# Rests for GpSimd after each group of gathers, in the three layers of a graph network

## The chip, the cores and the metric

The kernel runs on one core of one Trainium2 chip. The metric is device microseconds (us) of one execution, taken as the median of several runs. Five engines work beside each other: TensorE (PE; its weight loads are PEld), VectorE (DVE), ScalarE (ACT), GpSimd (POOL) and SyncE (SP, which here only issues transfers). They meet by semaphores: an instruction adds to one when it is done, another engine waits until it has reached a value. A DMA adds 16 when it has landed.

## The reference

Four graph layers run over 6250 nodes of 128 features and 100,000 edges (sorted by destination). Cut to what matters:

```
h = relu(layernorm(x)); x = x + gelu(batchnorm(W_fuse [h, mean of h[src] by dst] + spectral filter of h))   # "layer 0"
h = relu(layernorm(x)); x = x + relu(segment_sum(sum_b coef[etype, b] * (h[src] @ W_b) * norm, dst) + bias) # "layer 1", relations
h = relu(layernorm(x)); x = x + transformer block whose attention is softmax over edges of
        leaky_relu(a_s[src] + a_d[dst]), messages h[src] * alpha, then a 512-wide feed-forward net          # "layer 2", attention
h = relu(layernorm(x)); x = x + relu(y10), y_{k+1} = 0.9 * A_norm y_k + 0.1 h, 10 steps                     # "layer 3", propagation
```

Self loops are added in layers 2 and 3. In all of them rows h[src] have to be fetched from HBM by index, 128 edges at a time.

## The kernel before

Edges are cut into 782 tiles of 128, nodes into 49 tiles of 128. A gather is one `indirect_dma_start` on GpSimd, which fetches the 128 source rows of one edge tile from a table in HBM into a slot on chip. GpSimd's queue is written out by hand, in program order, and so are the queues of the other engines; nothing is scheduled by a tool except the order of layer 3, which a plan sets (below).

- Layer 1 (`relations`): GpSimd gathers all 782 tiles into a ring of 32 slots (L949 to L956). Every eighth gather waits, from the 33rd on, until PE has used the tiles of the slots (`tile_used`). A semaphore of four, `node_part`, tells of landings, one for each batch of eight. DVE makes the matrix of a tile (L2399), PE multiplies (L1697), and PE waits for a batch of eight as a whole before its first tile (L1690). ACT and DVE make coefficients and spread results in between (L1180, L2371, PE's L1652).
- Layer 2 (`attention`): batches of 14 tiles, 56 in all. GpSimd gathers into three slots of a batch each (L964 to L971) and waits, before each half of seven, until the batch three earlier has been weighted (`rows_weighted`, DVE's L2521). Within a batch the work is a chain over DVE, PE and ACT: scans over segments (L2491 to L2498), PE's expansion of node values to edges (L1755), which DVE reduces for each half (L2502), exponents (L2508 to L2514), ACT's exponentials (L1276, L1277), weights by PE (L1822), DVE's weighting (L2521) and PE's sums (L1774). DVE and PE do residual, normalization and feed-forward work between.
- Layer 3 (`after_l2`): a dense part and a gathered part. The first 40 node tiles are computed from an adjacency matrix in fp8, loaded again in every step in pieces of 1 MB into a ring of four (SP's L734). They go in 10 chunks of 4 node tiles, each 49 x 2 = 98 matmuls of 512 columns (L1950), 980 in a step. When a chunk is complete PE adds to `chunk_made`; ACT copies the sums (L1438), and ten matmuls later PE turns them (L1962). The last 9 node tiles ("pooled") are summed over 145 gathered edge tiles, in 37 groups of four (the last has one), in a ring of five groups. GpSimd waits for the group's slot (`edge_used`) and then issues four gathers (L998 to L1006); DVE makes selection matrices (L2835, the "hots"); PE multiplies a group when its gathers have landed (L1980) and adds to `edge_used`. The gathers of a step start when all stores of the step before have landed (`y_out`, L996).

The order of layer 3 is a list of entries that are sorted by a due number, and each engine goes through it in that order (`plan`, L363 to L378). A step is 980 units long, one for each dense matmul. Group g of the edges is due at EDGE_LAG + EDGE_GAP * g = 64 + 20 g, its selection matrices 2.5 gaps earlier, and a pooled node tile with the last group that it needs. With 37 groups the last one stands at 784, so the final 196 matmuls of a step have no edges between them.

## Time and profile before

| | us |
|---|---|
| median of 3 runs | 6364.14 (6346.76 to 6377.13) |
| the profiled execution, as timed | 6340.74 |
| its span, first to last instruction | 6339.0 |
| layer 1, first gather to last edge product | about 717 to 1956 |
| layer 2, first gather to last weighting | about 1977 to 3387 |
| layer 3, first dense matmul to last | about 3476 to 6329 |
| busy: PE, DVE, ACT, POOL | 4586.7, 2607.1, 1020.4, 3186.3 |
| mean granted clock of TensorE | 0.847 of full speed |

The profile names an instruction by engine, line of the kernel, operation and tiles. Behind it stands in square brackets how long the engine had been idle and who ended that wait; "issue" means that the profile shows no releaser, "remote" that the semaphore's update was not found on an engine of this core. One execution is shown; matmuls are pipelined, and their ends are modelled. The granted clock is given as a share: 1.0 is 2.4 GHz, 0.5 is 1.2 GHz.

### The profile page before, as it was taken

Reading aid. Unit: us, or ns where it says so; the run is one execution under the profiler, and the core shown is the slowest. Engines: PE = TensorE matmul, PEld = TensorE weight load, DVE = VectorE, ACT = ScalarE, POOL = GpSimd, SP = SyncE. Lnnn points to the kernel's source line nnn. Section 1 sums busy time; section 2 is a strip of 40 time slices with the busy share of each in tenths; the row PEclk is TensorE's granted clock in tenths of the full one; section 3 lists DMA queues with packets and bytes.
Section 4 is the critical chain, followed back from the end, with each engine's and each line's share of the span. In section 5 each row is a group of like instructions: output and inputs, shape, how many; then the busy total and the mean of one; then the engine's idle time right before and its main releaser. Section 6 shows DMA issues by size and latency. Waiting matters only on the chain.

```text
span 6339.0 us, 68624 instructions
## 1 busy us (share of the span) xinstructions
PE 4586.7 (72%) x24174; PEld 2870.9 (45%) x24174; DVE 2607.1 (41%) x8500; ACT 1020.4 (16%) x2920; POOL 3186.3 (50%) x3205
## 2 busy tenths in 40 slices
PE   3767467887873444445545889888989789888988
PEld 2556355655653443444444434444434344444434
DVE  6778434444443454555667222222222222222222
ACT  4657311111110000011223000000000000000000
POOL 3454365565564555555550636354453636354453
PEclk8889678998886666667767999999999899999999
DMA  5222222222222222322221545454545445554544
GB/s 133 72 77 81 75 55 54 56 60 52 52 57 58 70 70 66 73 69 68 66 70 62 164 146 171 152 165 150 166 153 163 147 152 165 156 163 152 161 151 137
DMA packets 454494, 682.92 MB, mean 108 GB/s; under 512 B 89794, under 2 KB 235880, under 8 KB 454129
## 3 DMA queue, kind: packets, MB, share of 16 engines
q1 hardware_dynamic: 346116, 463.55, 23.3%
q0 software_dynamic: 101664, 211.69, 13.3%
q8 instruction: 198, 3.24, 0.2%
q10 hardware_dynamic: 6364, 3.20, 0.2%
q14 instruction: 152, 1.24, 0.1%
HBM read 595.40 MB, written 83.11 MB: 107 GB/s over the span
## 4 chain that ended last, share of the span: by engine, by line
PE 42%; another core or an unknown queue 26%; DVE 18%; issue 9%; ACT 3%; POOL 1%; DMA 1%; SPq 0%; DVEq 0%; ACTq 0%; POOLq 0%
PE ps L1950 26%; PE ps L1697 5%; DVE E L2399 3%; PE pt L1980 3%; DVE B L2479 2%; PE pt L2043 1%; DVE arena L2521 1%; DVE O L2975 1%; PE ps L1774 1%; PE pt L1665 1%; POOL A L1038 1%; PE ps L1962 1%; PE ps L2034 1%; DVE scores L2971 1%
## 5 line engine op out<-in xcount | busy, mean ns | idle before, releaser
L1950 PE MATMUL ps<-arena,E 128*128 128x512 fp8e4 x4900 | 1141.1, 387 | 85.4 <-issue 54.6
L1950 PE MATMUL ps<-arena,A 128*128 128x512 fp8e4 x4900 | 1130.4, 385 | 42.3 <-issue 41.2
L1003 POOL DMA_INDIRECT arena<-table,src_i x725 | 695.3, 959 | 793.5 <-DMA table<-E 415.4
L968 POOL DMA_INDIRECT E<-gat_table,src_i x782 | 758.1, 969 | 645.5 <-DVE arena L2521 374.6
L1003 POOL DMA_INDIRECT arena<-x_spill,src_i x725 | 695.5, 959 | 742.3 <-DMA x_spill<-A 353.6
L953 POOL DMA_INDIRECT arena<-table,src_i x782 | 740.8, 947 | 588.6 <-issue 221.2
L1697 PE MATMUL ps<-E,arena 128*128 128x352 f32 (+22 forms) x2932 | 772.5, 416 | 257.4 <-DVE E L2399 172.0
L1950 PEld LDWEIGHTS ps<-arena,E 128*128 128x128 f16 x4900 | 486.1, 99 | 651.3 <-issue 145.7
L1950 PEld LDWEIGHTS ps<-arena,A 128*128 128x128 f16 x4900 | 485.3, 99 | 598.8 <-issue 85.6
L1697 PEld LDWEIGHTS ps<-E,arena 128*128 128x128 f32 x2932 | 507.9, 208 | 454.0 <-DVE E L2399 209.1
L2847 DVE SCALAR_TENSOR_TENSOR C<-ps,sc_b,scores 128x128 f32<-128x128 f32 x400 | 112.6, 344 | 1124.0 <-PE ps L1962 903.5
L2399 DVE SCALAR_TENSOR_TENSOR E<-arena,pt 128x512 f32<-128x512 bf16 (+5 forms) x782 | 480.3, 674 | 162.8 <-remote 76.7
L1774 PE MATMUL ps<-arena,B 128*128 128x144 f32 x2244 | 504.4, 372 | 58.6 <-issue 58.0
L1774 PEld LDWEIGHTS ps<-arena,B 128*128 128x128 f32 x2244 | 409.4, 247 | 78.6 <-issue 76.2
L1038 POOL DMA_INDIRECT A<-first_rows,src_i x145 | 274.6, 1894 | 261.8 <-PE pt L2018 167.1
L2043 PE MATMUL pt<-arena,E 128*128 128x258 f16 x1960 | 317.7, 284 | 40.7 <-issue 30.5
L1507 ACT ACTIVATE E<-ps 128x490 fp8e4<-128x490 f32 (+1 forms) x520 | 306.8, 596 | 201.5 <-PE ps L2034 106.8
L2975 DVE TENSOR_SCALAR O<-arena 128x245 bf16<-128x245 bf16 x1040 | 243.4, 316 | 134.3 <-remote 76.5
L2860 DVE SCALAR_TENSOR_TENSOR scores<-pt,sc_b,scores 128x128 f32<-128x128 f32 x90 | 31.6, 351 | 647.1 <-PE pt L1980 372.6
L1822 PE MATMUL pt<-ident,E 128*128 128x128 f32 x56 | 23.1, 413 | 372.7 <-ACT E L1237 306.6
L1438 ACT ACTIVATE O<-ps 128x512 f32<-128x512 f32 x100 | 59.6, 596 | 1441.1 <-remote 757.6
L2034 PE MATMUL ps<-O,scores 128*128 128x245 bf16 x1040 | 204.6, 280 | 61.2 <-ACT E L1507 39.6
(351 smaller groups left out, 4873.8 us busy)
## 6 DMA issues: line engine op xcount, KB each, us to landing
arena<-adj SPq DMA_DIRECT2D x200, 1024.0 KB
arena<-adj SPq DMA_DIRECT2D x100, 1088.0 KB
adj<-E SPq DMA_DIRECT2D x40, 784.0 KB
O<-dst_rows SPq DMA_DIRECT2D x112, 224.0 KB
arena<-table,src_i POOLq DMA_INDIRECT x1507
x_spill<-A SPq DMA_DIRECT2D x50, 256.0 KB
E<-gat_table,src_i POOLq DMA_INDIRECT x782
E<-in_etype SPq DMA_DIRECT2D x781, 16.0 KB
```

The lines of the kernel that those rows point to most:

```text
L953: pool.indirect_dma_start(out=rows_ring[:, k % RING, :], out_offset=None, in_=table, in_offset=bass.IndirectOffsetOnAxis(ap=src_i[:, k:k + ...
L968: pool.indirect_dma_start(out=att_rows[:, b % 3 * AB + at, :], out_offset=None, in_=gat_table, in_offset=bass.IndirectOffsetOnAxis(ap=src_ ...
L1003: pool.indirect_dma_start(out=y_rows[:, g % ERING, k, :], out_offset=None, in_=(table, x_spill)[half], in_offset=bass.IndirectOffsetOnAxis ...
L1038: pool.indirect_dma_start(out=rows0[:, x % (2 * EG0), :], out_offset=None, in_=first_rows, in_offset=bass.IndirectOffsetOnAxis(ap=src_i[:, ...
L1507: act.activation(made[:, i % MADE, :, 2 * BD * q:2 * BD * q + w], ps[pair % 4][:, 0:w * NT].rearrange("p (d j) -> p j d", j=NT), ACT.Copy, ...
L1697: mm = pe.matmul(ps[m % 4][:, (lo - WD * m) * BASES:(hi - WD * m) * BASES], rows_ring[:, k % RING, :], m_ring[:, k % MS, lo - first_dst(k) ...
L1774: mm = pe.matmul(ps[i % 2][:, 0:WL2], edge_hot[:, (2 * b + half) % 3, k % AH, i % 2 * P:(i % 2 + 1) * P], weighted_rows[:, b % 2, k, :], s ...
L1950: mm = pe.matmul(chunk_banks[n % 2][:, 0:len(some) * P], y[:, i, h * D:(h + 1) * D], adj_ring[:, piece % ADJ_RING, 0:len(some), at:at + P] ...
L2034: pe.matmul(ps[pair % 4][:, h * BW:(h + 1) * BW], hot_src[:, g % SRC, :], hot_code[:, g % HOT, 0:BW], start=True, stop=True).then_inc(sem( ...
L2043: mm = pe.matmul(bank0_of(m)[:, 0:2 * LO], made[:, m % MADE, j, :], y16[:, j, :], start=(j == 0), stop=(j == NT - 1))
L2399: dve.scalar_tensor_tensor(m_ring[:, k % MS, w, :], bc(iota_h[:, w], BASES), dst_rel[:, k:k + 1], row_bc(made_c[:, c % 2, at, :], w.stop - ...
L2975: dve.tensor_scalar(hot_code[:, g % HOT, 0:BW], iota_w[:, 0:BW], slot_c[:, g // P, g % P:g % P + 1], None, ALU.is_equal).then_inc(sem("hot ...
```

## The change

Three waits are added to GpSimd's queue, and one number of the plan is changed.

- Layer 1: behind every fourth gather GpSimd waits until these gathers have landed.
- Layer 2: the same behind gathers 5, 10 and 14 of a batch of 14.
- Layer 3: the same behind every group, so behind four gathers (one in the last group).
- EDGE_GAP goes from 20 to 25: the edge groups stand 25 units apart, the last at 964 of 980.

```diff
-TURN_LAG, STORE_LAG, EDGE_LAG, EDGE_GAP = 10, 26, 64, 20
+TURN_LAG, STORE_LAG, EDGE_LAG, EDGE_GAP = 10, 26, 64, 25
...
+LANDED, LANDED_AT = 4, (4, 9, 13)
...                                          # relations(), behind gather k
                     ).then_inc(node_part[q % RGROUPS], 16)
+                    if k % LANDED == LANDED - 1:
+                        pool.wait_ge(node_part[q % RGROUPS], 16 * (q // RGROUPS * CB + k % CB + 1))
...                                          # attention(), behind gather `at` of batch b
                     ).then_inc(sem(f"rest_in{b % 3}" if at else f"first_in{b % 3}"), 16)
+                    if at in LANDED_AT:
+                        pool.wait_ge(sem(f"rest_in{b % 3}"), 16 * (b // 3 * (AB - 1) + at))
...                                          # after_l2(), behind the gathers of group g
                                     ).then_inc(y_in[g % ERING], 16)
+                                pool.wait_ge(y_in[g % ERING], y_in_before[g % ERING] + (2 * pairs + half) * row_loads[g % ERING]
+                                             + 16 * sum(group_size(q) for q in range(g % ERING, g + 1, ERING)))
```

In GpSimd's queue at the start of layer 1 (arena is the ring of rows, table the HBM table; x31 means 31 more alike) there stood, before:

```order
L953 DMA arena<-table,src_i 128x128 [waits x1_done,aggT,table1]
L953 DMA arena<-table,src_i 128x128 x31
L953 DMA arena<-table,src_i 128x128 [waits tile_used]
L953 DMA arena<-table,src_i 128x128 x7
```

and now:

```order
L954 DMA arena<-table,src_i 128x128 [waits x1_done,aggT,table1]
L954 DMA arena<-table,src_i 128x128 x3
L954 DMA arena<-table,src_i 128x128 [waits node_part0]
L954 DMA arena<-table,src_i 128x128 x3
L954 DMA arena<-table,src_i 128x128 [waits node_part0]
```

The gathers are the same and stand in the same order; each fourth is followed by a wait for `node_part`, and no more than four can be on their way. Layers 2 and 3 read alike, with the semaphores of the batch and of the group.

In PE's queue at the end of a step of layer 3 (L1950 and L1957 are the dense matmuls, of this step with E and of the next with A; L1980 and L1987 the products of edge groups; L1962 and L1969 the turns of a chunk) there stood, before:

```order
L1980 MATMUL pt<-arena,weight_e 128x256 x4
L1950 MATMUL ps<-arena,E 128x512 x20
L1980 MATMUL pt<-arena,rows 128x256
L1950 MATMUL ps<-arena,E 128x512 x10
L1962 MATMUL ps<-ident,O 128x128 x4
L1950 MATMUL ps<-arena,E 128x512 x98
L1962 MATMUL ps<-ident,O 128x128 x4
L1950 MATMUL ps<-arena,E 128x512 x86
L1950 MATMUL ps<-arena,A 128x512 x12
```

and now:

```order
L1987 MATMUL pt<-arena,weight_e 128x256 x4
L1957 MATMUL ps<-arena,E 128x512 x26
L1987 MATMUL pt<-arena,rows 128x256
L1957 MATMUL ps<-arena,E 128x512 x14
L1957 MATMUL ps<-arena,A 128x512 x12
L1969 MATMUL ps<-ident,O 128x128 x4
```

The last edge group moved from 194 dense matmuls before the end of its step to 14 before it. The number of instructions on PE, DVE and ACT is what it was.

## Rows read from the trace of the kernel before

**Rows 1.** The page: the chain's shares by engine, and the gathers of layer 3.
```profile
PE 42%; another core or an unknown queue 26%; DVE 18%; issue 9%; ACT 3%; POOL 1%; DMA 1%; SPq 0%; DVEq 0%; ACTq 0%; POOLq 0%
...
L1003 POOL DMA_INDIRECT arena<-table,src_i x725 | 695.3, 959 | 793.5 <-DMA table<-E 415.4
...
L953 POOL DMA_INDIRECT arena<-table,src_i x782 | 740.8, 947 | 588.6 <-issue 221.2
```

**Rows 2.** Windows over layers 1, 2, 3: length, then busy us by engine, clock, DMA.
```profile
717.00:1956.00 1239.00, 920.03 (x4302) 692.14 (x4302) 541.55 (x1092) 178.55 (x395) 741.35 (x784) 0.86 0.23 57
1977.00:3387.00 1410.00, 678.62 (x4110) 585.45 (x4111) 769.16 (x2217) 165.19 (x558) 758.06 (x782) 0.67 0.28 68
3476.00:6329.00 2853.00, 2485.84 (x12086) 1210.63 (x12086) 705.63 (x3003) 196.68 (x586) 1390.79 (x1450) 0.94 0.51 156
```

**Rows 3.** Timeline (start, length, engine): first gather of steps 1 and 9, layer 3.
```profile
3761.20 0.94 POOL L1003 DMA_INDIRECT arena<-x_spill,src_i  x1 [68.99 <-DMA x_spill<-A]
...
6050.20 0.94 POOL L1003 DMA_INDIRECT arena<-x_spill,src_i  x1 [69.89 <-DMA x_spill<-A]
```

**Rows 4.** Timeline of PE, layer 3, a chunk while GpSimd has nothing to issue.
```profile
4282.37 21.32 PE L1950 MATMUL ps<-arena,E 128*128 128x512 fp8e4 x98
```

**Rows 5.** Timeline, layer 3, start of step 2: chunk 0 ends, ACT answers.
```profile
4035.74 2.75 PE L1950 MATMUL ps<-arena,E 128*128 128x512 fp8e4 x12
...
4044.14 0.94 POOL L1003 DMA_INDIRECT arena<-table,src_i  x1 [70.00 <-DMA table<-E]
...
4051.15 0.87 DVE L2835 TENSOR_SCALAR rows<-w_gat,dst_f 128x256 f16<-128x256 bf16 x4 [7.04 <-PE pt L1980]
...
4056.81 4.48 PE L1950 MATMUL ps<-arena,E 128*128 128x512 fp8e4 x20
...
4079.55 0.94 POOL L1003 DMA_INDIRECT arena<-table,src_i  x1 [0.30 <-issue]
...
4083.55 0.60 ACT L1438 ACTIVATE O<-ps 128x512 f32<-128x512 f32 x1 [43.04 <-remote]
...
4090.51 0.60 PE L1980 MATMUL pt<-arena,weight_e 128*128 128x256 f16 x4
...
4091.14 0.87 DVE L2835 TENSOR_SCALAR weight_e<-w_gat,dst_f 128x256 f16<-128x256 bf16 x4 [2.22 <-PE pt L1980]
4091.89 0.94 POOL L1003 DMA_INDIRECT arena<-table,src_i  x1 [2.47 <-PE pt L1980]
```

**Rows 6.** Timeline, step 4: last gather of groups 0 and 1, and their products.
```profile
4619.73 0.94 POOL L1003 DMA_INDIRECT arena<-table,src_i  x1 [0.30 <-issue]
...
4622.27 0.60 PE L1980 MATMUL pt<-arena,rows 128*128 128x256 f16 x4
...
4624.79 0.94 POOL L1003 DMA_INDIRECT arena<-table,src_i  x1 [0.30 <-issue]
...
4628.26 0.61 PE L1980 MATMUL pt<-arena,rows 128*128 128x256 f16 x4 [1.08 <-DMA arena<-table,src_i]
```

**Rows 7.** Timeline, layer 1: coefficients made and awaited; the last gather.
```profile
743.19 0.63 PE L1652 MATMUL pt<-arena 128*128 128x32 f32 x4
...
769.30 0.94 POOL L953 DMA_INDIRECT arena<-table,src_i  x1 [0.30 <-issue]
...
774.22 0.23 DVE L2371 TENSOR_TENSOR pt<-pt,weight_e 128x64 f32<-128x64 f32 x1 [35.52 <-remote]
...
1935.23 0.94 POOL L953 DMA_INDIRECT arena<-table,src_i  x1 [0.30 <-issue]
```

**Rows 8.** Timeline, layer 2: one burst of 14 gathers; the last two weightings.
```profile
2952.26 0.94 POOL L968 DMA_INDIRECT E<-gat_table,src_i  x1 [7.67 <-DVE arena L2521]
...
2969.11 0.94 POOL L968 DMA_INDIRECT E<-gat_table,src_i  x1 [0.30 <-issue]
...
2972.24 0.51 DVE L2502 TENSOR_REDUCE arena<-ps 128x112 f32<-128x336 f32 x1 [6.39 <-remote]
...
3365.52 2.08 DVE L2521 TENSOR_TENSOR arena<-E,pt 128x896 f32<-128x896 f32 x2
...
3386.74 2.08 DVE L2521 TENSOR_TENSOR arena<-E,pt 128x896 f32<-128x896 f32 x2
```

## The prediction

> **What bounds the kernel now.** I read the page's chain first. Only 42% of it is PE; 26% stands as "another core or an unknown queue" [rows 1], on a kernel of one core. So for a quarter of the time somebody waited for a semaphore whose update the chain doesn't place. Then I read the windows of the layers: none is full. PE is busy 920 of 1239 us in layer 1, 679 of 1410 in layer 2, 2486 of 2853 in layer 3, and GpSimd half of each [rows 2]. Last, the timeline at the longest "remote" waits.
>
> There the same thing shows each time. In step 2 of layer 3 the last matmul of chunk 0 is the twelfth of the run that starts at 4056.81 (66 and 20 of the chunk's 98 stand before it), so it is issued at 4059.2. ACT waits for that one semaphore, and starts at 4083.55 [rows 5]: 24 us late. In this time PE gets through a handful of matmuls and then stands; DVE does nothing. The one engine that runs is GpSimd: gather after gather at a pitch of 1.25 us, from 4044.14 to 4079.55 with one pause of 2 us. In layer 1, PE's coefficients were done by 743.8, and DVE, which waits for them, starts at 774.22, with GpSimd issuing until 769.30 [rows 7]. In layer 2, GpSimd issues 14 in a row from 2952.26 to 2969.11, and DVE's reduction gets its release at 2972.24, after 6.39 us of waiting [rows 8]. So: **while GpSimd issues a long run of gathers, semaphore updates of other engines, PE's above all, are not seen until the run is over and its gathers have landed.**
>
> How long a run is needed? In the same burst of layer 3, PE's update at 4051.0 reached DVE at once (4051.15), with six gathers issued in a row; the one at 4059.2, with twelve, did not [rows 5]. After a pause, with four in a row, an update at 4091.11 takes 0.03 us to DVE [rows 5]. I place the onset between the sixth and the twelfth gather. The change never lets more than five be under way.
>
> What the stalls cost: a step of layer 3 takes (6050.20 - 3761.20) / 8 = 286.1 us [rows 3]. PE's own work is 980 matmuls at 21.32 / 98 = 0.2175 us [rows 4], so 213, and 37 edge groups and 10 turns at about 0.6 each [rows 5], 28 at most: 241. Some 45 us of each step are stall.
>
> **The change part by part.** The gathers are the same in number. What is added is a rest: the next gather starts after the last one's landing instead of 1.25 us after its start.
>
> *How long a landing takes* is not a row by itself. Bounds: in step 4 PE's product starts 2.54 us after the last gather of group 0 and 3.47 after that of group 1 [rows 6]; both hold the landing and PE's own start of perhaps a quarter. Landing: 2.3 to 3.2. In layers 1 and 2, where DMA is busy 0.23 and 0.28 of the time, against 0.51 in layer 3 [rows 2], I take the low end; in layer 3, 2.8, the middle, since adjacency pieces of 1 MB run beside the gathers. The restart of GpSimd in layer 3 is seen: PE's group ends at 4091.11, the gather that waited for it starts at 4091.89 [rows 5], so 0.78 (there GpSimd passes two more waits and an update of its own). In layers 1 and 2 it is less, 0.25 by my choice, as for PE.
>
> *Layer 1.* 782 gathers at 741.35 / 784 + 0.30 = 1.25 us [rows 2, 5] are 977 us. 195 rests, each 2.3 + 0.25 - 1.25 = 1.3 longer than a pitch, are 254. Together 1231, from 717 to 1948; today the last gather starts at 1935.23 [rows 7], so its pitch ends at 1936.5. So GpSimd becomes the bound, 12 us later than today. But today PE is 20 us behind at the end (1956 against 1936 [rows 2, 7]), since it is a ring of 32 tiles behind and held; PE is busy only three quarters of the time, so it will keep up and end some 8 us after the last gather: 1956. Sum: 0. Ends: -10, and with landing at 3.2, 195 x 0.9 = +175.
>
> *Layer 2.* 56 batches take 1410 us, 25.2 each [rows 2]. GpSimd would need 14 x 1.27 (758.06 / 782 + 0.30 [rows 2, 5]) + 3 x 1.3 = 21.7. The chain of a batch without gathers beside it is seen at the end: the last two weightings are 21.2 apart [rows 8], with residual work in it. Both have room to spare against 25.2, and they now overlap, as the reduction of rows 8 no longer waits for the burst. The slot ring is three batches deep. I take 22.0 a batch: 56 x 22.0 + 22 for the last one's chain = 1254, against 1410: **-156**. Ends: 24 a batch -44; 21.2 -200.
>
> *Layer 3.* Group: three pitches of 0.959 + 0.30 = 3.78 [rows 1, 5], landing 2.8, restart 0.75: 7.33. PE can take a group each 25 x 0.2175 + 0.6 + 0.2 = 6.2 us, so GpSimd becomes the bound and PE waits about 1.1 us at each group. A step then is: 8.4 from its first matmul to its first gather (4044.14 - 4035.74 [rows 5]; the stores that this waits for are due where they were), 36 x 7.33 = 264, the last gather's landing 2.8, its product 0.3, and the 14 matmuls that still follow, 3.0: 278.5. Against 286.1: -7.6, times nine, and -2 for step 0: **-70**. The new gap is part of this: at 20, 194 matmuls (42 us) would follow the last group, and the step would be 317. Ends, with 2.3 and 3.2: 260.5 and 293, so -250 and +60.
>
> DVE's, ACT's and SP's work is unchanged. A wait on GpSimd holds only gathers behind it; those who wait for them are PE's groups and batches, which is counted above. Sum: 0 - 156 - 70 = -226. The profiled execution took 6340.7 us, 23 less than the median of the runs, so 6115 there and **6140** against the median.
>
> *Two rules of the Trainium skill.* The page "DMA: Bandwidth & Descriptors", section "Rules for kernel authors", says to issue a DMA early, do other work and wait late, since a fixed cost (about 2.0 us for one from GpSimd, most of it the receipt) then overlaps. The rows agree with the size (2.54 less PE's start), and by that rule alone the change can only lose; that is the third rival below. The page "TensorE: Matmul & The Clock Gate", section "Architectural detail: the array is 16× 32×32, not 1× 128×128", gives GpSimd's queue 8 strictly ordered places. It says nothing of other engines' semaphores; if a full queue is what holds them, four or five gathers never fill it. The rows allow this, with an onset between six and twelve, and don't prove it.
>
> **The rivals.**
>
> *The holds end, and layer 3 gains more* (0.13). If landings come near 2.3 there, the step is 260 and the whole -400: 5965. For it: nothing bursts any more. Against: 3.47 in rows 6.
>
> *Layer 2 keeps its pace* (0.12). If its chain, not GpSimd's run, sets the 25 us, a batch stays at 24: -44 - 70, so 6250. For it: PE at a clock of 0.67 and a chain over three engines [rows 2]. Against: 21.2 in rows 8.
>
> *The rests expose the landings and nothing else is bound by them: slower* (0.06). The place is layer 3: GpSimd's 36 groups in a row, under the full adjacency traffic that a faster PE asks for. With a group at 8.8 us (landing 4.2) the step is 333, +47 each, so +420 for layer 3, and with layer 2's -156 the sum is +265: 6630. It decides from where layer 3 loses what layer 2 wins: 17 us a step more than today, 303, a group of 8.0, a landing of 3.5. Against: rows 6 have 3.47 only with PE's start in it.
>
> *Short runs hold the updates too* (0.08). Then PE's update waits for each group's landing; a batch stays at 25, and a step, bound by GpSimd or PE, near 286: -20 to +10, so 6360. Against: the updates at 4051.0 and 4091.1 [rows 5].
>
> **How the numbers follow.** My forecast, 6140, has 0.61, with its own range 6060 to 6220. The range 6030 to 6330 leaves out most of the first rival, the slower one and that of no change. What a measurement of this kernel tells from none is about 0.5%, 32 us. Faster: 0.61 + 0.13 + 0.12 = 0.86; same 0.08; slower 0.06.
>
> **What would show it.** In the profile after: the chain's share of "unknown queue" falls well below 26%. ACT's copy of a chunk follows its last matmul by 0.4 us in every step. GpSimd's gathers come in fours with 3.5 us between starts across a rest in layer 3, and 2.5 in layers 1 and 2; its longest idle releaser is its own gathers' landing. PE waits about 1 us at each edge group (L1987), by "DMA arena<-table" and "x_spill"; step length 275 to 282. Layer 2 lasts 1220 to 1290, layer 1 stays at 1230 to 1250. PE's granted clock in layer 3 rises from 0.94, as no stall of 24 us is left for it to fall in. Wrong would be: remote waits of more than 5 us that remain with four gathers on their way (the mechanism), steps over 290 (the landing), or a layer 2 of 1350 and more.

## The result, and the profile after

| | us | against before |
|---|---|---|
| before, median of 10 runs | 6349.23 (6335.68 to 6377.13) | |
| changed, median of 10 runs | 6472.35 (6447.8 to 6491.44) | ratio 1.018, 95% interval 1.0158 to 1.0203 |
| the changed kernel's profiled execution, and its span | 6464.16, 6462.4 | span +123.4 |

The forecast was 6140 with a range of 6030 to 6330. The change makes the kernel 1.8% slower.

The page of the changed kernel first: the chain's shares, and the gathers of layers 3 and 1 [rows 1].

```profile
POOL 22%; DMA 20%; issue 11%; PE 11%; DVE 1%; ACT 0%; POOLq 0%; another core or an unknown queue 0%; DVEq 0%
POOL arena L1008 14%; DMA arena<-x_spill,src_i 8%; POOL E L971 8%; DMA arena<-table,src_i 8%; PE ps L1957 7%; DMA E<-gat_table,src_i 4%; PE pt L1987 2%; PE ps L1908 0%; PE ps L1781 0%; PE ps L1969 0%; DVE B L2486 0%; ACT A L1310 0%; ACT C L1310 0%; PE pt L1789 0%; POOLq L490 0%
...
L1008 POOL DMA_INDIRECT arena<-table,src_i x725 | 691.5, 954 | 912.0 <-DMA arena<-table,src_i 295.8
...
L954 POOL DMA_INDIRECT arena<-table,src_i x782 | 739.6, 946 | 668.6 <-DMA arena<-table,src_i 365.6
```

The "unknown queue" fell from 26% to 0. In its place stand GpSimd (22%) and the landing of its own gathers (20%). The shares add up to 65% of the span: the chain, followed back from the end, is lost before layer 1 is reached, so it speaks of layers 3 and 2. The gathers take what they took; the idle time before them is now ended by their own data, where table and spill stores ended it before.

The three layers in windows (length, busy us of PE, PEld, DVE, ACT, POOL, then clock, DMA share, GB/s), beside [rows 2]:

```profile
709.00:1980.00 1271.00, 947.42 (x4200) 716.51 (x4201) 535.01 (x1068) 176.49 (x390) 724.17 (x766) 0.84 0.21 54
2033.00:3340.00 1307.00, 623.28 (x4105) 563.32 (x4105) 775.12 (x2212) 175.87 (x555) 763.66 (x782) 0.68 0.30 73
3432.00:6455.00 3023.00, 2571.37 (x12090) 1217.19 (x12088) 715.65 (x3011) 196.48 (x590) 1382.84 (x1450) 0.94 0.47 148
```

Cut where the first gather of each layer starts, in both traces, the 123.4 us fall into: the start 8.4 earlier; layer 1 +64 (1259.8 to 1324.1 from its first gather to that of layer 2); layer 2 -100 (1502.3 to 1402.1); layer 3, to the end, +168 (2859.3 to 3027.0). Forecast were 0, -156 and -70.

A step of layer 3 [rows 3]: the first gathers of steps 1 and 9 are (6153.11 - 3726.06) / 8 = 303.4 us apart, against 286.1.

```profile
3726.06 0.94 POOL L1008 DMA_INDIRECT arena<-x_spill,src_i  x1 [15.88 <-DMA x_spill<-A]
...
6153.11 0.94 POOL L1008 DMA_INDIRECT arena<-x_spill,src_i  x1 [15.87 <-DMA x_spill<-A]
```

The start of step 2, the place of [rows 5]:

```profile
4031.40 0.94 POOL L1008 DMA_INDIRECT arena<-table,src_i  x1 [15.90 <-DMA table<-E]
...
4042.66 0.95 POOL L1008 DMA_INDIRECT arena<-table,src_i  x1 [0.30 <-issue]
4045.26 0.61 PE L1987 MATMUL pt<-arena,rows 128*128 128x256 f16 x4 [1.75 <-DMA arena<-table,src_i]
4045.71 4.48 PE L1957 MATMUL ps<-arena,E 128*128 128x512 fp8e4 x20
4046.02 0.94 POOL L1008 DMA_INDIRECT arena<-table,src_i  x1 [2.41 <-PE pt L1987]
...
4047.64 0.60 ACT L1445 ACTIVATE O<-ps 128x512 f32<-128x512 f32 x1 [19.87 <-PE ps L1957]
```

ACT's copy of chunk 0 starts 16.2 us after the step's first gather, in the middle of PE's run, and its releaser is named: PE. Before, it started 39.4 us after it, released by "remote". So the holds are gone, as forecast. But look at GpSimd: from 4042.66, the fourth gather of its group, to 4046.02 are 3.36 us. PE's product, 4045.26, has waited 1.75 us for the landing. Where the profile names PE L1987 as GpSimd's releaser, both had waited for the same landing, and PE was only the last to be seen.

### The profile page after: what moved, and what is told of

Its sections match the earlier page's. It is cut to its first block, busy times and chain, and to the rows that moved or that the text cites. A ratio compares the mean times of both kernels' runs of the same rounds, so it can differ in the third digit from the quotient of the medians.

```text
span 6462.4 us, 68771 instructions
## 1 busy us (share of the span) xinstructions
PE 4667.9 (72%) x24174; PEld 2900.6 (45%) x24174; DVE 2625.6 (41%) x8500; ACT 1031.6 (16%) x2920; POOL 3184.5 (49%) x3205
## 3 DMA queue, kind: packets, MB, share of 16 engines
q14 instruction: 153, 1.25, 0.1%
## 4 chain that ended last, share of the span: by engine, by line
POOL 22%; DMA 20%; issue 11%; PE 11%; DVE 1%; ACT 0%; POOLq 0%; another core or an unknown queue 0%; DVEq 0%
POOL arena L1008 14%; DMA arena<-x_spill,src_i 8%; POOL E L971 8%; DMA arena<-table,src_i 8%; PE ps L1957 7%; DMA E<-gat_table,src_i 4%; PE pt L1987 2%; PE ps L1908 0%; PE ps L1781 0%; PE ps L1969 0%; DVE B L2486 0%; ACT A L1310 0%; ACT C L1310 0%; PE pt L1789 0%; POOLq L490 0%
## 5 line engine op out<-in xcount | busy, mean ns | idle before, releaser
L1957 PE MATMUL ps<-arena,E 128*128 128x512 fp8e4 x4900 | 1165.2, 396 | 29.6 <-DVEq L2814 29.6
L1957 PE MATMUL ps<-arena,A 128*128 128x512 fp8e4 x4900 | 1159.4, 394 | 0.0
L1704 PE MATMUL ps<-E,arena 128*128 128x352 f32 (+22 forms) x2932 | 834.1, 440 | 325.5 <-DMA arena<-table,src_i 325.4
L1704 PEld LDWEIGHTS ps<-E,arena 128*128 128x128 f32 x2932 | 549.2, 223 | 519.9 <-DMA arena<-table,src_i 354.4
L1957 PEld LDWEIGHTS ps<-arena,E 128*128 128x128 f16 x4900 | 498.3, 102 | 611.3 <-issue 120.4
L1957 PEld LDWEIGHTS ps<-arena,A 128*128 128x128 f16 x4900 | 497.3, 101 | 576.6 <-issue 79.9
L1781 PE MATMUL ps<-arena,B 128*128 128x144 f32 x2244 | 471.8, 361 | 0.0
L1781 PEld LDWEIGHTS ps<-arena,B 128*128 128x128 f32 x2244 | 386.9, 238 | 7.8 <-issue 5.1
L2842 DVE TENSOR_SCALAR weight_e<-w_gat,dst_f 128x256 f16<-128x256 bf16 x360 | 80.2, 301 | 606.2 <-PE pt L1987 606.2
L1987 PE MATMUL pt<-arena,rows 128*128 128x256 f16 x1170 | 177.4, 294 | 168.1 <-DMA arena<-x_spill,src_i 93.0
```

The costliest lines, as they stand in the source:

```text
L1704: mm = pe.matmul(ps[m % 4][:, (lo - WD * m) * BASES:(hi - WD * m) * BASES], rows_ring[:, k % RING, :], m_ring[:, k % MS, lo - first_dst(k) ...
L1781: mm = pe.matmul(ps[i % 2][:, 0:WL2], edge_hot[:, (2 * b + half) % 3, k % AH, i % 2 * P:(i % 2 + 1) * P], weighted_rows[:, b % 2, k, :], s ...
L1957: mm = pe.matmul(chunk_banks[n % 2][:, 0:len(some) * P], y[:, i, h * D:(h + 1) * D], adj_ring[:, piece % ADJ_RING, 0:len(some), at:at + P] ...
L1987: mm = pe.matmul(edge_banks[i % 2][:, 0:2 * D], step_hot[g % EHOT][:, k, i % 2 * P:(i % 2 + 1) * P], y_rows[:, r, k, :].bitcast(F16), star ...
```

## The experiments

Sixteen labels ran, three rounds each; one of them, gap25, holds the kernel before unchanged (below). Each ratio is against runs of before made beside it, whose medians lay between 6340.4 and 6374.5, so it isn't the quotient of the column. "Layer 1" is the stretch from its first to its last gather (1217.7 us in the profiled run of before), "batch" the mean distance of the batches' first gathers in layer 2 (24.5), "step" the mean from the first gather of step 1 to that of step 9 (286.1). "Late" is how much of a step's updates came late: for each adjacency piece that PE gives back, the start of SP's transfer into it minus the start of the matmul that frees it; 0.4 us is normal, those over 1 us are summed, less 0.4 each, per step; the second number is the longest. How far a figure moves with no change of code: layer 1 took 1217.7 us in before and 1230.2 in gap25, which is the same text, and 1169.6 and 1147.3 in two kernels whose layer 1 is the same (eights_gap25, settle_rested). So differences of under about 20 us in that column tell nothing.

| kernel | median us | ratio, 95% interval | layer 1 | batch | step | late, longest |
|---|---|---|---|---|---|---|
| before | 6349.2 | | 1217.7 | 24.5 | 286.1 | 61, 24.4 |
| changed | 6472.4 | 1.018 (1.0158 to 1.0203) | 1296.4 | 23.0 | 303.4 | 0, 0.7 |
| rest_l1 | 6396.3 | 1.0094 (1.0063 to 1.0126) | 1294.4 | 24.5 | 286.6 | |
| rest_l2 | 6242.0 | 0.9849 (0.9817 to 0.9882) | 1223.0 | 23.0 | 286.5 | |
| rest_l3 | 6492.0 | 1.0245 (1.0211 to 1.0279) | 1216.0 | 24.4 | 303.9 | 0, 0.7 |
| gap25 (same kernel as before) | 6349.4 | 1.0018 (0.9992 to 1.0045) | 1230.2 | 24.4 | 286.3 | 61, 24.6 |
| eights | 6236.8 | 0.9785 (0.9752 to 0.9817) | 1167.6 | 23.1 | 288.9 | 6, 3.8 |
| lagged | 6294.7 | 0.9888 (0.9851 to 0.9924) | 1246.4 | 23.1 | 285.4 | 61, 24.4 |
| opening | 6209.9 | 0.9751 (0.9718 to 0.9784) | 1217.4 | 21.8 | 288.7 | 59, 21.5 |
| sixes | 6817.0 | 1.0705 (1.0664 to 1.0746) | 1195.6 | 23.1 | 346.4 | 0, 0.7 |
| eights_gap25 | 5768.2 | 0.9078 (0.9012 to 0.9145) | 1169.6 | 21.8 | 249.0 | 11, 3.5 |
| twelves_gap25 | 5904.8 | 0.9280 (0.9214 to 0.9346) | 1166.9 | 21.8 | 264.1 | 48, 13.6 |
| pause_gap25 | 5842.9 | 0.9191 (0.9125 to 0.9257) | 1166.6 | 21.7 | 257.0 | 32, 21.0 |
| no_settle | 6375.4 | 1.0011 (0.9979 to 1.0042) | 1297.9 | 23.1 | 292.9 | 0, 0.5 |
| eights_no_settle | 5830.9 | 0.9149 (0.9088 to 0.9210) | 1171.2 | 21.9 | 259.0 | 40, 13.6 |
| l1_twelves | 5888.8 | 0.9243 (0.9181 to 0.9305) | 1188.4 | 21.9 | 262.2 | 52, 13.0 |
| settle_rested | 5710.8 | 0.8984 (0.8948 to 0.9020) | 1147.3 | 21.8 | 250.0 | 9, 3.5 |
| longer_break | 5714.7 | 0.8993 (0.8957 to 0.9029) | 1147.7 | 21.9 | 251.2 | 8, 3.7 |

### One part of the change at a time

**rest_l1, rest_l2, rest_l3, gap25.** The first three are the kernel before with one of the added waits (rest_l3 with the gap too). gap25 was meant to be the gap alone, but its kernel is the text of before, word for word:

```diff
# rest_l1
+if k % 4 == 3: pool.wait_ge(node_part[q % RGROUPS], ...)
# rest_l2
+if at in (4, 9, 13): pool.wait_ge(sem(f"rest_in{b % 3}"), ...)
# rest_l3
+pool.wait_ge(y_in[g % ERING], ...)
# rest_l3 alone; gap25 has no edit at all
-EDGE_GAP = 20
+EDGE_GAP = 25
```

> Rests behind each group of four gathers in layer 1 alone, gap 20. Theory A (each part costs what GpSimd's series of issue, landing and restart costs in its own layer, and the parts add up): in the changed kernel the gathers of layer 1 run from 709.1 to 2005.6, 79 us longer than before (717.6 to 1935.2), 6.64 us for four; so layer 1 is 65 to 80 us longer here, the later layers stay as before, and the whole is +70, ratio 1.011. Rival B (layer 1's loss in the changed kernel came from elsewhere, since my sum for it was 0): layer 1 stays within 10 us of before, ratio 1.000 to 1.002. Rests of landing 2.26 and restart 0.6 behind each four in both cases.

> Rests behind gathers 5, 10 and 14 of a batch in layer 2 alone, gap 20. Theory A (parts add up): layer 2 at 23.0 us a batch as in the changed kernel (25.2 before, 1285 against 1362 us for the gathers), so -75 to -120 us, ratio 0.981 to 0.988. Rival B (the gain in layer 2 was only the slack left over from a longer layer 1, or from the clock): within 20 us, ratio over 0.997. Layers 1 and 3 as before, steps of 286 with holds of 20 to 24 us.

> Rests behind each group of four in layer 3, with the gap of 25 that came with them. Theory A (rests expose landing 2.9 and restart 1.15 per group, 36 groups in series bind the step): steps of 300 to 305 against 286, +150 to +170 us, ratio 1.024 to 1.027; no stretch of more than 5 us in which ACT waits for PE's last matmul of a chunk. Rival B (steps of 303 only because the clock or the state of the chip after a changed layer 2 differs): steps within 5 us of 286, ratio 0.995 to 1.008.

> Only the number that sets the gap between PE's edge groups, 25 in place of 20, no rests at all. My prediction counted it as part of layer 3 alone: with rests it takes 180 matmuls in place of 194 out of what follows the last group. Theory A: without rests PE is held by late semaphore updates and not by where its groups stand, so steps stay at 284 to 288, ratio 0.998 to 1.003. Rival B: the gap moves groups away from the gathers' landings and gains or loses by itself: over 5 us a step, ratio below 0.992 or above 1.008; then the rests of layer 3 cost another amount than the 303 against 286 shows.

The three went by theory A: +0.9%, -1.5%, +2.45%. Their sum is +1.9%, the change +1.8%. So the parts add, and the layers can be argued one by one. The layers' own figures repeat those of the changed kernel (1294 against 1296 us, 23.0 a batch, 303.9 against 303.4).

gap25 decides nothing between its theories. In its trace 20 dense matmuls stand between two edge groups, as in before, where the changed kernel has 24 and 26 by turns:

```profile
4040.86 0.61 PE L1980 MATMUL pt<-arena,rows 128*128 128x256 f16 x4
4041.31 4.48 PE L1950 MATMUL ps<-arena,E 128*128 128x512 fp8e4 x20
4046.75 0.61 PE L1980 MATMUL pt<-arena,rows 128*128 128x256 f16 x4 [0.96 <-DMA arena<-table,src_i]
```

That its steps took 286.3 us and its median 6349.4 shows how well a run repeats. What the gap of 25 does without any rest in layer 3 was never measured.

### What a rest costs

**no_settle.** The changed kernel, less GpSimd's update of its own semaphore behind the wait for a used group:

```diff
 pool.wait_ge(sem("edge_used"), ...)
-settle(pool)
```

> The changed kernel, with one step less in GpSimd's restart in layer 3: behind its wait for a used group it no longer raises the semaphore by which it tells itself that the wait is over. My prediction's restart was 0.75, and the changed kernel has 1.15 (median) between the landing and the next gather. Theory A (each wait and update in the restart is paid in series, 0.3 to 0.5 us, 36 times a step): restart 0.7 to 0.85, steps of 288 to 293 in place of 303, the whole 6330 to 6380, ratio 0.995 to 1.005. Rival B (the restart is the delay with which a landing is seen, whatever stands behind the wait): restart 1.1, steps of 300 to 305, ratio 1.016 to 1.022.

Theory A. From the landing (the last packet of the group's gathers) to the next gather are 0.63 us (median) in place of 1.15, a step is 292.9 in place of 303.4, and the whole is level with before. A rest of no_settle, and one of the changed kernel:

```profile
4634.25 0.94 POOL L1007 DMA_INDIRECT arena<-table,src_i  x1 [0.30 <-issue]
4637.84 0.95 POOL L1007 DMA_INDIRECT arena<-table,src_i  x1 [2.65 <-DMA arena<-table,src_i]
```

```profile
4670.74 0.94 POOL L1008 DMA_INDIRECT arena<-table,src_i  x1 [0.30 <-issue]
4675.55 0.56 PEld L1987 LDWEIGHTS pt<-arena,weight_e 128*128 128x128 f16 x4 [4.06 <-DMA arena<-table,src_i]
4675.55 1.03 PE L1987 MATMUL pt<-arena,weight_e 128*128 128x256 f16 x4 [3.56 <-DMA arena<-table,src_i]
...
4676.31 0.94 POOL L1008 DMA_INDIRECT arena<-table,src_i  x1 [4.62 <-DMA arena<-table,src_i]
```

In the second, the landing ends PE's wait at 4675.55; GpSimd, which waited for the same, issues at 4676.31, 0.76 us later. Only half of the 18 us that 36 shorter restarts save comes back, since the landings got longer: a mean of 3.14 us in place of 2.86. A landing also varies: this one came 4.8 us after the start of its last gather, while the changed kernel has a median of 2.35.

**sixes.** Layer 3's rests with the old gap of 20, layer 1's behind each sixth gather, layer 2 as in the change.

> Layer 3's rests behind every group but with the old gap of 20 (my prediction put 42 us of matmuls behind the last group then, and a step of 317); layer 1 rests behind each sixth gather; layer 2 as in rest_l2. Theory A: a step is 8.6 + 36 x 7.93 + 42 = 336, +450 us for layer 3, so the gap of 25 was worth over 30 us a step; layer 1 is GpSimd's series, 977 + 130 x 1.6 = 1185, 33 less than before. The whole near 6680. Rival B (PE's order does not matter so much, since it catches up while GpSimd rests): steps of 300 to 310, the whole 6380 to 6450.

Theory A for the step, with 10 us more than expected, 346 (and so 6817 us for the whole, where 6680 was expected). So with rests behind each four the gap of 25 is worth 43 us a step (346.4 against 303.4): what stands behind the last group then runs after the gathers and not beside them. Layer 1's gathers take 1196, 101 less than with rests behind each fourth: 65 rests less at 1.55 each.

### Fewer rests

**eights, opening.** Rests behind each eighth gather in layers 1 and 3 (eights); in layer 3 only in the burst that opens a step, in layer 2 two rests in place of three (opening):

```diff
# eights
+if k % 8 == 7: pool.wait_ge(node_part[q % RGROUPS], ...)
+if g % 2 == 1: pool.wait_ge(y_in[g % ERING], ...)
# opening
+if at in (6, 13): pool.wait_ge(sem(f"rest_in{b % 3}"), ...)
+if g in (1, 3): pool.wait_ge(y_in[g % ERING], ...)
```

> Fewer rests: behind each eighth gather in layer 1, behind each second group (eight gathers) in layer 3 with gap 20; layer 2 as in rest_l2 (ratio 0.985 alone). Theory A (holds need more than eight in a row, and a rest costs landing 2.3 to 2.9 plus restart 0.6 to 1.15 less one pitch): GpSimd needs 98 x 11.6 = 1138 us in layer 1 (1218 before) and 18 x 12.9 = 233 us in a step of layer 3, under PE's own 241, so layer 1 gains 60 us, steps fall from 286 to 255-265, the whole is 5900 to 6050. Rival B (a run of eight already holds the updates until it has landed, as the records of before suggest, where all updates behind eight in a row came over 1 us late, by 3 to 7 us): steps of 280 to 300, layer 1 within 30 us of 1218, the whole 6200 to 6350.

> In layer 3 rests only behind groups 1 and 3 of a step, the burst of 20 gathers that opens it, gap 20, layer 1 without; in layer 2 two rests a batch, behind gathers 7 and 14, in place of three. Theory A (most of a step's 45 us of stall is the hold behind the opening burst, 20 to 24 us at chunk 0): steps fall to 265-275; a run of seven is short enough in layer 2, where GpSimd's series is 1.6 us shorter a batch: 21.4 to 21.8 against 23.0. The whole 6030 to 6120. Rival B (the stalls are spread over the step, and PE catches up after the opening, since its ring lets it): steps within 4 us of 286, the whole 6150 to 6250.

eights: the steps came as rival B said, 289, and for neither reason. The late updates are gone (6 us a step), so A was right on the holds; but PE waits for gathers (17 waits and 38.9 us in step 2 alone). GpSimd's gathers take 234 us of a step, and 44 us of matmuls still follow the last landing, as the gap is 20; with the 8.6 before the first gather that is the step. In layer 1, eight in a row gain: 1168, 50 less than before.

opening: in layer 3, B (the whole, 6210, too). With the burst broken, ACT is on time at chunk 0 (its copy starts at 3901.08, and PE ended the chunk at 3900.7), and the hold comes back 20 us later, in the unbroken run that follows. GpSimd (first and last of 24 in a row), and SP, which waits for a piece that PE gave back at 3923.22:

```profile
3910.68 0.94 POOL L1005 DMA_INDIRECT arena<-table,src_i  x1 [2.41 <-DMA arena<-table,src_i]
...
3939.52 0.94 POOL L1005 DMA_INDIRECT arena<-table,src_i  x1 [0.30 <-issue]
3945.60 0.94 POOL L1005 DMA_INDIRECT arena<-table,src_i  x1 [5.13 <-PE pt L1986]
```

```profile
3944.72 0.36 SPq L734 DMA_DIRECT2D arena<-adj  x1
```

21.5 us late, until the run is over. So a step's stall isn't bound to its opening; it comes wherever the next long run is. In layer 2, A: two rests give 21.8 us a batch against 23.0 with three, so seven in a row cost less than the rest that they save.

**eights_gap25, twelves_gap25.** Rests and gap together: eights in layer 1, opening's two rests in layer 2, rests behind every second (third) group in layer 3, and the gap of 25.

```diff
-EDGE_GAP = 20
+EDGE_GAP = 25
+if g % 2 == 1: pool.wait_ge(y_in[g % ERING], ...)   # twelves_gap25: g % 3 == 2
```

> Rests behind each eighth gather in layer 1 (1168 us in eights against 1218 before), behind gathers 7 and 14 of a batch in layer 2 (21.8 us a batch in opening against 24.4), and in layer 3 behind each second group, now with gap 25 in place of 20. Theory A (in eights nothing held PE any more, but a step was GpSimd's 236 us of gathers plus 44 us of matmuls that the gap of 20 left behind the last group): those 44 shrink to 5, and a step is 8.6 + 236 + 3 + 5 = 250 to 256, so -300 us in layer 3; with -50 and -140 the whole is 5820 to 5920. Rival B (something else sets the 286 of a step, such as the adjacency's transfers or PE's clock, since neither 20, nor 25, nor the end of the holds moved it): steps of 280 to 290, the whole 6130 to 6200.

> As eights_gap25 but in layer 3 a rest only behind each third group: twelve gathers in a row. Theory A (the updates are held from seven or eight in a row on, until the run has landed): the series of GpSimd is shorter, 12 x (11.8 x 1.25 + 4.1) = 220 us, but each run holds the updates for 5 to 12 us, and PE stands for part of it: steps of 262 to 285, behind eights_gap25. Rival B (only GpSimd's series counts): steps of 240 to 250, better than eights_gap25.

eights_gap25 is 9.2% faster than before, somewhat more than expected: steps of 249.0. The windows of its layers:

```profile
715.00:1920.00 1205.00, 943.01 (x4318) 704.61 (x4318) 550.94 (x1139) 190.63 (x426) 741.81 (x784) 0.86 0.24 61
1930.00:3180.00 1250.00, 633.59 (x4155) 568.95 (x4155) 782.54 (x2225) 175.80 (x560) 760.03 (x782) 0.69 0.31 77
3265.00:5750.00 2485.00, 2398.78 (x12088) 1190.07 (x12089) 715.74 (x3004) 195.22 (x586) 1391.83 (x1450) 0.99 0.58 180
```

In layer 3 PE is busy 2399 of 2485 us, at a clock of 0.99 (it was 2486 of 2853 at 0.94 [rows 2]): PE bounds it at last. twelves_gap25 went by theory A as well: twelve in a row bring back 48 us of late updates a step, and 15 us of step. The rests of eights alone left a step at 289; with the gap of 25 it falls to 249. So the rests don't shorten a step without the gap. Whether the gap would do so without the rests is open, and it may well do part: the kernels with a gap of 24 or 25 and runs of eight and twelve lie near a line, from 8 to 11 us of late updates and steps of 249 to 251 up to 48 to 52 us and 262 to 264. My estimate from these rows, carried on to the 61 us of late updates that before has, is a step of some 269 with the gap alone. By it the gap and the rests share the 37 us about evenly.

### What ends a hold

**lagged.** GpSimd waits for the landing of the group before the one it has just issued (in layer 1, of the batch before), so its wait is met before it begins.

```diff
+if g >= 1: pool.wait_ge(y_in[(g - 1) % ERING], ...)
```

> GpSimd waits for the landing of the batch (layer 1, eight gathers) or group (layer 3, four, gap 20) before the one just issued, so that it never more than briefly stands while no more than 8 to 16 are under way; layer 2 as in rest_l2. Theory A (a backlog of gathers not yet landed holds the updates): holds vanish and no landing is exposed: steps of 255 to 262, layer 1 at 1100 to 1150, the whole near 5850 to 5950. Rival B (it is GpSimd's unbroken issuing itself that holds them, whatever has landed; a landing takes 2.3 to 2.9 us and four more gathers 5.0, so this wait never stops it): ACT is still 20 to 24 us late behind the opening burst of a step, steps stay at 284 to 290, layer 1 at 1218, the whole near 6240, the gain of layer 2 alone.

Rival B for the steps: 285.4. The whole is 6295 where B put 6240, and layer 1 is 28 us longer than in before, of which about 12 can be scatter. GpSimd's run, and ACT's answer to the end of chunk 0, which PE reached at 4004.93:

```profile
3995.16 0.95 POOL L1007 DMA_INDIRECT arena<-table,src_i  x1 [0.30 <-issue]
3996.41 0.95 POOL L1007 DMA_INDIRECT arena<-table,src_i  x1 [0.30 <-DMA arena<-table,src_i]
...
4019.09 0.95 POOL L1007 DMA_INDIRECT arena<-table,src_i  x1 [0.30 <-issue]
4022.74 0.95 POOL L1007 DMA_INDIRECT arena<-table,src_i  x1 [2.70 <-issue]
```

```profile
4029.09 0.60 ACT L1446 ACTIVATE O<-ps 128x512 f32<-128x512 f32 x1 [42.66 <-remote]
```

Here at most the group just issued can be on its way when the next begins, and ACT is 24.2 us late all the same. But this bound binds nothing, for there was no backlog to take away: by the packets in the trace of before, a gather of layer 3 lands a median of 2.2 us after its start from the ninth of a run on, at a pitch of 1.25 us. So two are under way at most times, deep in a run whose updates are 24 us late, and over the whole layer never more than five (lagged: never more than five as well). So a backlog is not the cause, and what goes with the holds is the issuing without a break. The same lag between layer 1's batches gained nothing either (1246).

**pause_gap25.** eights_gap25, with a break of GpSimd's own making in place of the wait for the landing in layer 3:

```diff
-if g % 2 == 1: pool.wait_ge(y_in[g % ERING], ...)
+if g % 2 == 1:
+    pool.memset(carry_rows[:, :, :], 0.0).then_inc(sem("made"), 1)
+    pool.wait_ge(sem("made"), 8 + len(pauses))
```

> As eights_gap25, but in layer 3 GpSimd doesn't wait for the landing behind each second group: it does 0.5 to 0.7 us of work of its own instead (a memset of a row that nobody reads, and a wait for it), so that the next gather starts some 0.8 us later than in an unbroken run, and about 1 us before the landing. Theory A (a hold ends when all gathers on their way have landed, so a pause that starts the next before the landing ends nothing): ACT stays 10 to 24 us late in the opening of a step, steps of 280 to 290. Rival B (any break in the issuing lets the updates through): lags under 4 us as in eights, and GpSimd's series is 3 us a pair shorter, so PE's own 241 to 248 bounds the step, the whole below eights_gap25.

Neither as it stood. The break is 2.3 us from gather to gather:

```profile
4049.20 0.94 POOL L1008 DMA_INDIRECT arena<-x_spill,src_i  x1 [0.30 <-issue]
4050.14 0.54 POOL L1015 MEMSET carry_rows<- 1x544 f32 x1
4051.49 0.95 POOL L1008 DMA_INDIRECT arena<-x_spill,src_i  x1 [0.81 <-issue]
```

Some updates get out in it, and holds of up to 21 us remain. The step is 257, so half a cure comes, with the gap, to most of the gain (what the gap has of it alone is open).

**eights_no_settle, l1_twelves.** eights_gap25 with the shorter restart of no_settle; and this with rests behind each twelfth gather in layer 1, and a gap of 24.

> eights_gap25 with the shorter restart of no_settle (0.63 in place of 1.15 us behind a landing in layer 3; the update is gone from every group, rested or not). Theory A (PE is now the bound of a step: it is busy 238 of 246 us, its gaps over 0.8 us are 11 us a step): the series shortens by 18 x 0.5 = 9 us a step, but PE gives back only a part, 2 to 5 us; the whole 5720 to 5755. Rival B (GpSimd's series still sets the step): 239 to 241, the whole 5670 to 5690. Rival C (GpSimd's lead is limited by PE anyway): no change, 5760 to 5775.

> As eights_no_settle, with rests behind each twelfth gather in layer 1 in place of each eighth, and a gap of 24 in place of 25 in layer 3. Theory A (layer 1: a run of twelve holds PE's and DVE's updates, but the series is only 65 x 16.6 = 1082 us, so the holds decide): gathers last 1150 to 1210, no better than the 1168 of eights. Rival B (the number of rests alone decides in layer 1): 1085 to 1110, -60 to -80 us. Layer 3 by the gap: 20 matmuls less between groups let 35 more stand behind the last group, 4 to 8 us a step longer if PE follows GpSimd's series, no change if PE is the bound.

eights_no_settle fell outside all three expectations: it is slower, 259 a step against 249, with 40 us of late updates in place of 11. GpSimd around a rest, and ACT's copy of a chunk that PE had ended at 4058.78:

```profile
4061.33 0.95 POOL L1006 DMA_INDIRECT arena<-x_spill,src_i  x1 [0.31 <-issue]
4064.13 0.95 POOL L1006 DMA_INDIRECT arena<-x_spill,src_i  x1 [1.85 <-DMA arena<-x_spill,src_i]
...
4070.15 0.60 ACT L1445 ACTIVATE O<-ps 128x512 f32<-128x512 f32 x1 [3.19 <-remote]
```

The update that was due at 4058.8 doesn't get out in the break of 2.80 us, though the gathers had all landed at 4063.53, and waits on through the next run. Counted over layer 3, with the adjacency pieces' updates that came over 1.2 us late: each rest of GpSimd that fell into an update's waiting either let it through (SP's transfer starts before GpSimd's next gather) or didn't:

| kernel | run before the break | break, gather to gather | let through | did not |
|---|---|---|---|---|
| pause_gap25 | 8 | 1.6 to 2.4 us | 3 | 16 |
| eights_no_settle | 8 | 2.4 to 2.9 | 26 | 36 |
| eights_gap25 | 8 | 2.9 to 3.8 | 51 | 0 |
| settle_rested | 8 | 3.2 to 3.8 | 45 | 0 |
| twelves_gap25 | 12 | 3.3 to 3.8 | 7 | 23 |

So 0.5 us less in the break lets more than half of the held updates miss it, and after twelve in a row a break of 3.3 to 3.8 is mostly too short (a longer one let 29 through and not 8, but there GpSimd mostly waited for PE itself). After four in a row none was late, not even in no_settle, whose shortest breaks are 2.7. l1_twelves: layer 1 takes 1188 against 1171, as theory A had it; the 17 us are within the scatter of that figure, but the 60 to 80 us of rival B are not there. Its steps of 262 with a gap of 24 are 3 us longer, under the 4 to 8 expected.

**settle_rested, longer_break.** The update only in front of groups that follow a rest (longer_break keeps the old one too, and so has two there).

```diff
 pool.wait_ge(sem("edge_used"), ...)
-settle(pool)
+if g % 2 == 0: settle(pool)
```

> eights_no_settle, with GpSimd's own update back in front of the groups that follow a rest, and only there. The held updates of all kernels so far come out a median of 2.6 us after the start of a run's last gather (eights_gap25, 9 in 10 within 2.8), and its breaks are 3.3 us and more from gather to gather, those of eights_no_settle 2.8 at the short end. Theory A (a break must be longer than that): break 3.3 again, late updates 11 us a step as in eights_gap25, steps 247 to 250, the whole 5750 to 5780. Rival B (a faster series of GpSimd brings PE and GpSimd out of step, whatever the break): steps 256 to 260, the whole 5820 to 5860.

> eights_gap25 with a second update of its own in front of each group that follows a rest: the break is 3.8 us in place of 3.3. Theory A (a break of 3.3 already lets every held update out): late updates stay at 11 us a step, and the series is 18 x 0.5 = 9 us longer: steps 252 to 258, the whole 5800 to 5860. Rival B (the 3.3 is still marginal, as 2.8 was): late updates fall further and steps stay at 247 to 250.

settle_rested: theory A for the steps. Breaks are 3.2 and more again, late updates 9 us a step, the step 250.0. So 0.5 us more of idling at 18 places saves 9 us in 259. It tells the update's place from a merely faster GpSimd, but not the length of the break from the update itself. For the length speaks pause_gap25, which has an update in its break and lacks the length. So does the time at which held updates come out: in breaks that GpSimd's next gather ended behind a landing, a median of 2.5 to 2.6 us after the start of the run's last gather, and at most 2.84, in eights_gap25, settle_rested and eights_no_settle alike. A break of 2.8 us ends just there, and one of 3.2 behind it; and the 26 that got through in eights_no_settle did so with no update of GpSimd's own in the break. longer_break did not make what it was meant to: a second update costs 0.08 us, not 0.5 (median break 3.46 against 3.38), and it only says that this changes nothing. These two reached layer 1 25 to 31 us earlier than eights_gap25 and ran it in 1147, 22 us less, with the same code up to there, so their medians near 5710 are no better version than 5768: their layer 3 is not faster.

## Why the prediction was wrong

- **"While GpSimd issues a long run of gathers, semaphore updates are not seen until the run is over"**: right. No update came over 0.7 us late in layer 3 with rests behind each four, and the unknown queue left the chain. "The onset between the sixth and the twelfth gather" was right: in before, updates with up to five gathers of a run before them came a median of 0.4 us late, with seven 2.0, with eight and more nearly all over 1. The words beside it, "the change never lets more than five be under way", named the wrong thing: by their landings no more than five are under way in before either. Nor does a hold end when "its gathers have landed": the update due at 4058.8 in eights_no_settle was still held after the landing at 4063.53.
- **"It is less, 0.25 by my choice, as for PE"** (the restart in layers 1 and 2) is the first step that failed. The value was chosen, not read from a row. Measured: 0.62 in both (means). With landings at 2.25 and 2.36 (2.3 forecast), a four in layer 1 takes 6.64 and not 6.31 us: 195 x 0.33 = 65 us, which is layer 1's +64 against 0. In layer 2, 3 x 0.36 explains why a batch takes 23.04 where 22.0 was taken: 56 x 1.04 = 58 us, and layer 2 gave 56 less than forecast.
- **"The restart of GpSimd in layer 3 is seen: ... 0.78"** is the same step, and the dear one; for layer 3 this is the term that failed. It was read from a wait for PE's semaphore, where the gather follows by 0.78. Behind a landing it is 1.15 in the median and 1.27 in the mean. A group took 7.93 us, not 7.33: landing 2.87 against 2.8, issue 3.80 against 3.78, restart 1.27 against 0.75. Over 36 groups that is 21.6 us a step, over ten steps 216 of the 238 between -70 and +168. no_settle takes 0.5 of the restart away and gets 10 of the 25 us (303.4 less 278.5) back, as its landings are longer.
- Together: 65 + 58 + 216 = 339, and the measured span less that is 216 us under before, where 226 were forecast. The plan of the sum held; one term in it, small and used some 720 times, was 0.4 to 0.5 us too small, in layer 3 since it was read from a wait of another kind, in layers 1 and 2 since it was guessed. The prediction's sign "steps over 290 (the landing)" came true, and its bracket did not: the landing was as forecast, the restart was not.
- **"PE's own work is 241; 45 us of each step are stall"**: nearly right (PE is idle for 38.0 us of a step in the trace of before). In eights_gap25, with hardly a stall left, a step is 249. And GpSimd did become the bound in every layer, as each part said; the changed kernel stands where the third rival put its point of decision, "303, a group of 8.0". That rival laid all of it on the landing (3.5); the landing stayed at 2.87, the restart made the rest, and layer 1 put 64 us on top.
- **"The new gap is part of this: at 20 ... the step would be 317"**: right in kind; 346 with the group as measured, against 303.
- **PE's clock**: forecast to rise from 0.94 in layer 3; it stayed at 0.94, since PE's waits are shorter but add up to more: in a step 19 over 0.8 us each, 44.0 us together and none over 5.7, against 12, 35.3 us and up to 18.3. It rose to 0.99 only where PE is busy without a stop.

The rule of the Trainium skill, page "DMA: Bandwidth & Descriptors", section "Rules for kernel authors", to issue early and wait late, came out right for the change as made, and wrong as a reason: lagged follows it in layers 1 and 3 and leaves the holds where they were, and the rests of layer 2 alone, against it, make the kernel 1.5% faster (rest_l2).

## What to carry to other kernels

When an engine's semaphore updates are late and GpSimd is issuing indirect transfers without a break, give it breaks: as few as keep its runs at about eight, and each long enough (3.2 us from gather to gather behind runs of eight here; 2.8 was not). Price a wait for a transfer's landing by a wait for a landing, not by one for another engine, and put it where its engine has slack. And look at what an edit leaves as the next bound: rests behind each eighth gather alone left a step at 289 us, with 44 us of matmuls behind the last landing, and together with the wider gap 249.

## What the runs showed of the hardware that was not expected

- PE's updates are held by GpSimd's unbroken issuing, not by the number of gathers under way: 24.4 us late in before, whose gathers land 2.2 us after their start, and 24.2 where each group's landing is awaited one group later; never over 0.7 us in layer 3 with a break behind each four.
- A break must have a length, and a longer one after a longer run: after eight gathers one of 2.9 to 3.8 us let all 51 held updates through, one of 2.4 to 2.9 us 26 and not 36 others, though the landing lay within it; after twelve, one of 3.3 to 3.8 let 7 through and not 23. What queue this drains no run here shows.
- GpSimd restarts 0.6 us after its gathers' last packet, and 1.15 us with one update of its own semaphore in between; a second update adds 0.08 us. Why the first costs six times the second stays open.
